# Layer-1 recurrence of a two-layer decoder: from pairs of tokens to quads with folded maps

**Profiler page.** One profiled execution on the slowest core, in us unless ns is written; L12 is line 12 of the kernel. 1 busy time (PEld: TensorE's weight loads), 2 busy tenths in 40 slices (PEclk: granted clock), 3 DMA queues, 4 the chain that ended last, 5 costly groups with the idle time before them and its releaser, 6 DMA issues.

```text
span 1531.1 us, 24680 instructions
## 1 busy us (share of the span) xinstructions
PE 1239.1 (81%) x8668; PEld 701.8 (46%) x8668; DVE 1037.7 (68%) x2987; ACT 642.8 (42%) x1314; POOL 462.8 (30%) x857
## 2 busy tenths in 40 slices
PE   4999999999999999798933694398627787777977
PEld 2344444444444443475622473256316565644521
DVE  5566666666664661214299789979998888956666
ACT  0255565565664656234202330132113444634555
POOL 2132322000000000000266456546563534422334
PEclk8699999999997999699977795689565756675876
DMA  3000000000000001122601520431250200010111
GB/s 102 15 3 17 17 19 2 17 2 18 2 17 2 2 1 57 45 69 69 145 14 42 117 83 0 99 80 36 64 95 6 68 1 8 1 70 7 63 63 70
DMA packets 64859, 61.49 MB, mean 40 GB/s; under 512 B 6449, under 2 KB 51537, under 8 KB 63553
## 3 DMA queue, kind: packets, MB, share of 16 engines
q1 hardware_dynamic: 56424, 44.83, 11.5%
q10 hardware_dynamic: 8312, 15.09, 3.3%
HBM read 45.62 MB, written 8.45 MB: 35 GB/s over the span
## 4 chain that ended last, share of the span: by engine, by line
DVE 29%; PE 19%; issue 4%; ACT 2%; SPq 2%; POOL 2%; DMA 1%; ACTq 0%; POOLq 0%; DVEq 0%
DVE terms L1075 6%; DVE terms L1080 5%; DVE hist L1083 4%; DVE sums L1078 3%; PE st_bank L786 3%; PE st_bank L776 2%; PE pv_bank L776 2%; DVE x_sb L845 1%; SPq L992 1%; PE st_bank L1379 1%; DVE dots L1037 1%; DVE o_seq L1120 1%; DVE mx L1460 1%; PE st_bank L1727 1%; DVE p L1455 1%
## 5 line engine op out<-in xcount | busy, mean ns | idle before, releaser
L644 ACT ACTIVATE probs<-st_bank 128x512 f32<-128x512 f32 (+3 forms) x576 | 271.7, 524 | 213.8 <-PE st_bank L471 212.5
L471 PE MATMUL st_bank<-q_t,k_t 32*128 32x512 f32 (+4 forms) x1152 | 311.3, 577 | 0.3 <-ACT probs L644 0.2
L451 PE MATMUL smax_bank<-k_t,q_t 32*128 32x512 f32 (+3 forms) x490 | 181.1, 573 | 6.6 <-DMA k_t<-qk_f 5.8
L495 PE MATMUL pv_bank<-probs,v_aug 128*32 128x256 f32 (+5 forms) x2048 | 158.6, 383 | 2.4 <-ACT heads_T L656 1.8
L471 PEld LDWEIGHTS st_bank<-q_t,k_t 32*128 32x128 f32 (+1 forms) x1152 | 105.5, 181 | 99.5 <-ACT probs L644 50.9
L451 PE MATMUL mix_bank<-k_t,q_t 32*128 32x512 f32 (+3 forms) x270 | 142.1, 607 | 0.0
L451 PE MATMUL st_bank<-k_t,q_t 32*128 32x512 f32 (+3 forms) x264 | 136.7, 599 | 0.1
L786 PEld LDWEIGHTS st_bank<-down,hidden 128*128 128x128 f32 x1024 | 120.8, 195 | 19.3 <-issue 11.9
L669 POOL TENSOR_SCALAR sdev<-meanvar 128x4 f32<-128x4 f32 x24 | 5.7, 237 | 404.8 <-DVE meanvar L546 404.8
L786 PE MATMUL st_bank<-down,hidden 128*128 128x128 f32 x1024 | 121.2, 278 | 5.2 <-DVE x_sb L845 5.2
L1075 DVE TENSOR_TENSOR terms<-hist,by_state 128x96 f32<-128x96 f32 x255 | 110.8, 435 | 6.0
(11 more groups left out here) (377 smaller groups left out, 2654.6 us busy)
## 6 DMA issues: line engine op xcount, KB each, us to landing
seqs<-scr_seq SPq DMA_DIRECT2D x40, 256.0 KB, 7.1
w_all<-scr_w SPq DMA_DIRECT2D x8, 1024.0 KB, 5.6
up<-in_up ACTq DMA_DIRECT2D x28, 256.0 KB, 2.9
down<-in_down ACTq DMA_DIRECT2D x28, 256.0 KB, 3.2
scr_seq<-dense SPq DMA_DIRECT2D x24, 256.0 KB, 2.4
q_t<-qk_f SPq DMA_DIRECT2D x32, 64.0 KB, 2.1
k_t<-qk_f SPq DMA_DIRECT2D x16, 73.6 KB, 2.2
x_sb<-in_x SPq DMA_DIRECT2D x4, 256.0 KB, 2.6
```

Of the source, the lines that this page charges most:

```text
L451: m = pe.matmul(to[:, 0:w], q_t[at, g, qt * P:(qt + 1) * P], k_t[at, g, 0:w], start=True, stop=True)
L471: pe.matmul(score_banks[u % 3][0:kn, 0:T - q0], k_t[at, g, k0:k0 + kn], q_t[at, g, q0:T], start=True, stop=True).then_inc(a.st, 1)
L495: m = pe.matmul(pv_bank[32 * j:32 * j + 32, q0 + at:q0 + at + w], v_aug[0:kn, kt, 4 * g + j, :], probs[0:kn, (2 * v + j // 2) % NPR, j % 2 ...
L644: act.activation(probs[0:kn, q % NPR, k, 0:T - q0], score_banks[u % 3][0:kn, 0:T - q0], ACT.Exp).then_inc(a.ex, 1)
```

**Timings so far.**

| what | value |
|---|---|
| time, median of 3 (lowest to highest) | 1527.88 us (1527.18 to 1529.12) |
| profiled execution: its own time / its span | 1532.92 us / 1531.1 us |
| busy: PE, DVE, ACT, POOL | 1239.1, 1037.7, 642.8, 462.8 us |
| mean granted PE clock over the span | 0.826 |
| first step of the recurrence starts / last starts | 758.3 us / 1344.8 us |
| 758 to 900 us (chunk 0): DVE, PE, POOL busy of 142 us | 124.3, 76.4, 80.1 us |
| 900 to 1035 us: DVE, PE, POOL busy of 135 us | 118.0, 86.6, 73.6 us |
| 1250 to 1346 us (chunk 3, with cross-attention): DVE, PE, POOL busy of 96 us | 81.9, 72.9, 37.9 us |

**Reference program.**

```python
def step(S, ins):
    r_t, w_t, k_t, v_t, a_t, b_t = ins
    Sa = jnp.einsum('bhvk,bhk->bhv', S, a_t)
    S = S * jnp.exp(w_t)[:, :, None, :] + Sa[..., None] * b_t[:, :, None, :] + v_t[..., None] * k_t[:, :, None, :]
    o = jnp.einsum('bhvk,bhk->bhv', S, r_t)
    return (S, o)
_, o = jax.lax.scan(step, S0, (tm(r), tm(w), tm(k), tm(v), tm(a), tm(b)))
```

**Patch.** DVE's step covers Q = 4 tokens. Ahead of the recurrence the maps of tokens 2, 3 and 4 of each quad are folded into those of the tokens before: for j = 2, 3, 4 POOL multiplies k and b of the earlier tokens with a, r and w of the later ones, PE sums the products over a head, DVE adds the folded part (`pool_fold`, `pe_fold`, `dve_fold`), and ScalarE keeps the sums with r (`act_fold`). This is done on the whole chunk in the layout before the trip through DRAM, and two more arrays (`aw`, `cds`) make that trip. In the recurrence, POOL makes the four products of v and k of each quad and leaves them as four separate terms; DVE's last instruction of a step sums 9 terms (before: 4). The output of the first three tokens of a quad is a sum of 14 products instead of 8 and a separate addition. `dve_dots`, `pool_pairs_a`, `pool_pairs_b` and `pool_outputs` are gone. The order of the work is written anew around it.

```diff
-HB, PB = 16, 8
+HB, Q = 16, 4
+QB = HB // Q
...
+            sp.wait_ge(r.kept, per(c, 5, V_ + 1))
+            leave(V_)
+            sp.wait_ge(r.wp, per(c, 3, 3))
+            leave(R_)
+            sp.dma_start(scr_aw[c].rearrange("b r x -> r b x"), aw.rearrange("p (b g) x -> p b (g x)", b=B)).then_inc(r.scr, 16)
+            sp.wait_ge(r.upd, per(c, 3, 3))
+            leave(K_)
+            leave(B_)
+            sp.wait_ge(r.cd, per(c, 3, 3))
+            sp.dma_start(scr_cd[c].rearrange("b h x -> h b x"),
+                         cds[0:P:DH, :, :].rearrange("p (b g) x -> p b (g x)", b=B)).then_inc(r.scr, 16)
             sp.wait_ge(r.scr, per(c, 96, 96))
...
+        def pool_fold(pool, c, j):
+            if j == 2:
+                pool.wait_ge(r.kept, per(c, 5, 4))
+                pool.wait_ge(r.unit, per(c, 2, 2))
+            else:
+                pool.wait_ge(r.upd, per(c, 3, j - 2))
+                pool.wait_ge(r.rdot, per(c, 3, j - 2))
+            pool.tensor_tensor(products_of(0, j - 1), ys(j - 1), over_ys(token(A_, j), j - 1), ALU.mult).then_inc(r.pr, 1)
+            pool.tensor_tensor(products_of(768, j - 1), ys(j - 1), over_ys(token(R_, j - 1), j - 1), ALU.mult).then_inc(r.rp, 1)
+            pool.tensor_tensor(ys(j - 1), ys(j - 1), over_ys(token(W_, j), j - 1), ALU.mult).then_inc(r.yw, 1)
...
+            pool.tensor_tensor(aw[:, :, j - 1], token(A_, j), token(W_, j - 1), ALU.mult)
+            pool.tensor_tensor(token(R_, j - 1), token(R_, j - 1), token(W_, j - 1), ALU.mult)
+            pool.tensor_tensor(aw[:, :, Q] if j == Q else token(W_, j), token(W_, j), token(W_, j - 1), ALU.mult).then_inc(r.wp, 1)
...
+        def dve_fold(dve, c, j):
+            dve.wait_ge(r.dot, per(c, 3, j - 1))
+            for rows, by in halves(j - 1, DOTS[j]):
...
+                m = dve.scalar_tensor_tensor(out=part, in0=by.rearrange("p (g x) -> p g x", x=2 * j - 2), scalar=float(DH),
+                                             in1=col.unsqueeze(2).to_broadcast([P, col.shape[1], 2 * j - 2]), op0=ALU.mult, op1=ALU.mult)
+            m.then_inc(r.tmp, 1)
+            dve.wait_ge(r.tmp, per(c, 3, j - 1))
+            dve.wait_ge(r.yw, per(c, 3, j - 1))
+            dve.tensor_tensor(ys(j - 1), ys(j - 1), products_of(0, j - 1), ALU.add).then_inc(r.upd, 1)
...
+            wide = [P, QB, Q, I, DH]
+            pool.tensor_tensor(terms[:, buf, :, 2 * Q + 1:3 * Q + 1, :, :],
+                               v_of(blk).rearrange("p i (q j) -> p q j i", j=Q).unsqueeze(4).to_broadcast(wide),
+                               seq_of(blk, K_).rearrange("p k (q j) -> p q j k", j=Q).unsqueeze(3).to_broadcast(wide), ALU.mult).then_inc(r.vk, 1)
...
-                dve.tensor_tensor(terms[:, buf, s, 0:3, :, :], prev.unsqueeze(1).to_broadcast([P, 3, I, DH]),
-                                  by_state[:, buf, :, :, s].unsqueeze(2).to_broadcast([P, 3, I, DH]), ALU.mult).then_inc(r.prod, 1)
+                g = n % (P // Q)
+                by = seq_aw[c % 2][:, :, (Q + 1) * g:(Q + 1) * g + Q + 1].rearrange("p k j -> p j k")
+                wide = [P, Q + 1, I, DH]
+                dve.tensor_tensor(terms[:, buf, q, 0:Q + 1, :, :], prev.unsqueeze(1).to_broadcast(wide),
+                                  by.unsqueeze(2).to_broadcast(wide), ALU.mult).then_inc(r.prod, 1)
...
-                dve.tensor_reduce(sums[:, buf, s, :, :], terms[:, buf, s, 0:2, :, :], AX.X, ALU.add).then_inc(r.sum, 1)
+                dve.tensor_reduce(sums[:, buf, q, :, :], terms[:, buf, q, 0:Q, :, :], AX.X, ALU.add).then_inc(r.sum, 1)
...
+                dve.tensor_tensor(terms[:, buf, q, Q + 1:2 * Q + 1, :, :], sums[:, buf, q, :, :].unsqueeze(3).to_broadcast(wide),
+                                  seq_of(blk, B_)[:, :, Q * q:Q * q + Q].rearrange("p k j -> p j k").unsqueeze(2).to_broadcast(wide),
+                                  ALU.mult).then_inc(r.outer, 1)
...
-                dve.tensor_reduce(hist[:, buf, s, :, :], terms[:, buf, s, 2:6, :, :].rearrange("p x i k -> p i k x"), AX.X,
+                dve.tensor_reduce(hist[:, buf, q, :, :], terms[:, buf, q, Q:3 * Q + 1, :, :].rearrange("p x i k -> p i k x"), AX.X,
...
             dve_rec_units(dve, 0)
-            dve_add0(dve, 1, 1)
-            dve_add0(dve, 1, 2)
-            dve_dots(dve, 0)
+            for e in (1, 2, 3):
+                dve_fold(dve, 0, e + 1)
+                dve_add0(dve, 1, e)
...
-                dve_steps(dve, c, 0, 4)
-                dve_add0(dve, c + 1, 3)
-                dve_steps(dve, c, 4, 12)
+                dve_steps(dve, c, 0, 8)
                 dve_add0(dve, c + 1, 4)
...
+                dve_steps(dve, c, 68, 76)
+                dve_fold(dve, c + 1, 2)
+                dve_steps(dve, c, 76, 84)
                 if second:
...
                     dve_route0_logits(dve, c + 2)
...
+                dve_fold(dve, c + 1, 3)
+                dve_steps(dve, c, 84, 92)
+                dve_fold(dve, c + 1, 4)
```

More of the change, by code:

```diff
@@ L164, in decoder @@
         pick_out = sr("pick_out", [P, 2 * B, P])
-        seqs = sr("seqs", [P, 2, 5, DH, P])
-        seq_v = sr("seq_v", [P, 2, DH // 2, P])
-        xs = sr("xs", [P, 2, B, P + 1])
[L168 to L174, removed]
-        state0 = sr("state0", [P, DH // 2, DH])
[L176 to L181, removed]
+        seqs, seq_aw, seq_cd, seq_v = [], [], [], []
+        for n in range(2):
+            seqs.append(sr(f"seqs_{n}", [P, 3, DH, P]))
+            seq_aw.append(sr(f"seq_aw_{n}", [P, DH, P // Q * (Q + 1)]))
+            seq_cd.append(sr(f"seq_cd_{n}", [P, P // Q, 18]))
+            seq_v.append(sr(f"seq_v_{n}", [P, DH // 2, P]))
+        xs = sr("xs", [P, 2, B, P + 1])
+        cds = sr("cds", [P, T // Q, 18])
+        state0 = sr("state0", [P, DH // 2, DH])
+        hist = sr("hist", [P, 2, QB, DH // 2, DH])
+        terms = sr("terms", [P, 2, QB, 3 * Q + 1, DH // 2, DH])
+        sums = sr("sums", [P, 2, QB, Q, DH // 2])
+        o_prod = sr("o_prod", [P, 2, QB, Q, DH // 2, DH + 6])
         o_seq = sr("o_seq", [P, 2, DH // 2, P])
@@ L872, in decoder @@
         r = signals("rec", "init load edge xx mixed proj kept sq raw n2 n2f n2s inv spread unit scr seq "
-                    "dprod dots kbd rows vkp vk prod sum outer step wr oprod osum omore oadd oscr oT mean cen osq var sd oinv ospread on gn gated bias wo res", at=norm_turn("r"))
+                    "pr rp yw wp dot tmp upd rdot cd vk prod sum outer step oprod osum oscr oT mean cen osq var sd oinv ospread on gn gated bias wo res", at=norm_turn("r"))
         rec_loads = [(w1a[:, :, :], "w1a"), (mix1[:, :], "mix1"), (bo1a[:, :], "bo1a"), (gn_w[:, :], "gn_w"), (gn_b[:, :], "gn_b"),
@@ L917, in dve_rec_mix @@
             dve.wait_ge(ln.xT, r.at(c) + 1)
+            if c and 0 in which:
+                dve.wait_ge(r.rdot, 3 * c)
             for n in which:
@@ L976, in sp_rec, with leave @@
             span = slice(c * P, (c + 1) * P)
[L977 to L981, removed]
-                sp.dma_start(scr_seq[n].rearrange("b r t -> r b t")[:, :, span], tiles(dense[:, n, :])).then_inc(r.scr, 16)
+            def leave(n):
+                sp.dma_start(scr_seq[n].rearrange("b r t -> r b t")[:, :, span], tiles(dense[:, n, :])).then_inc(r.scr, 16)
@@ L983, in sp_rec @@
             sp.wait_ge(r.scr, per(c, 96, 96))
             if c >= 2:
[L986 to L992, removed]
+                sp.wait_ge(r.osum, (c - 1) * NB)
@@ new lines, in sp_rec @@
+            for half in range(2):
+                to = slice(64 * half, 64 * half + 64)
+                for n in (V_, K_, B_, R_):
+                    rows = scr_seq[n].rearrange("b (h k) t -> (b h) k t", h=H)
+                    if n == V_:
+                        sp.dma_start(seq_v[c % 2][to], rows[:, 4 * half:4 * half + 4, span]).then_inc(r.seq, 16)
+                    else:
+                        sp.dma_start(seqs[c % 2][to, PLACE[n], :, :], rows[:, :, span]).then_inc(r.seq, 16)
+                sp.dma_start(seq_aw[c % 2][to], scr_aw[c].rearrange("b (h k) x -> (b h) k x", h=H)).then_inc(r.seq, 16)
+                sp.dma_start(seq_cd[c % 2][to].rearrange("p g x -> p (g x)"), scr_cd[c].rearrange("b h x -> (b h) x")).then_inc(r.seq, 16)
@@ new lines, in decoder, with ys, token, over_ys @@
+        YS = slice(K_, B_ + 1, B_ - K_)
+        flat = xi[:, :, :].rearrange("p n t -> p (n t)")
+        aw = sq[:, :, :].rearrange("p n t -> p (n t)")[:, 0:T // Q * (Q + 1)].rearrange("p (g x) -> p g x", x=Q + 1)
+        def ys(j):
+            return dense[:, YS, :].rearrange("p y (g q) -> p g y q", q=Q)[:, :, :, 0:j]
+        def token(n, j):
+            return dense[:, n, :].rearrange("p (g q) -> p g q", q=Q)[:, :, j - 1]
+        def over_ys(col, j):
+            return col.unsqueeze(2).unsqueeze(3).to_broadcast([P, T // Q, 2, j])
@@ new lines, in products_of, with halves @@
+        def products_of(first, j):
+            return flat[:, first:first + 2 * j * T // Q].rearrange("p (g y s) -> p g y s", y=2, s=j)
```

(154 more changed lines are left out.)

143 lines of the change are left out of this document (60 added, 83 removed).

**Forecast.** DVE was taken to bound the kernel almost everywhere between 758 and 1346 us. Some 83 us less DVE work, less 27 for experts, 21 at the start and 8 to 10 of waits, left about 26: 1502 us, between 1458 and 1540.

**Effect.** New time over old: 0.9892, so faster.

| what | before | after |
|---|---|---|
| time, median of 10 runs each (lowest to highest) | 1528.92 us (1520.22 to 1535.04) | 1512.53 us (1506.17 to 1517.27) |
| ratio, 95% interval | | 0.9892 (0.9871 to 0.9914) |
| profiled execution: its own time / its span | 1532.92 / 1531.1 us | 1510.49 / 1508.7 us |

What follows compares the result with a forecast made beforehand.

Steps and rivals of the forecast that it cites:

- The quad: DVE's four step instructions in the recurrence: 2.24 us per four tokens instead of 2.99, so 128 of them save 95 us.
- The long sum: DVE's sum over 288 elements in a four-token step: 660 ns, by the slope from the 373 to the 602 ns row.
- the short one: DVE's sum over 128 elements in a four-token step: about 300 ns, between the 220 and the 373 ns rows.
- The two multiplications: DVE's products in a step, grown to 160 and 128 elements: 625 and 530 ns, at 3 ns an element.
- Output sums and folds on DVE: Extra DVE work: about 12 us for longer output sums and, an estimate, 18 us for the folds of three chunks.
- Experts: Recurrence while experts are worked: PE needs 7.1 us per expert, so about 136 of 512 tokens gain nothing, some 27 us.
- Start: Ahead of chunk 0's first step: its folds, three rounds through POOL, PE and DVE between experts, cost about 21 us.
- Waits for the folds in the other chunks: Chunks after chunk 0: DVE waits some 8 to 10 us in all for POOL's folds, queued behind its output products.
- Together: DVE's work in the recurrence falls by some 83 us; after losses to experts, start and fold waits about 26 us remain.

**Why the prediction was right, and where its terms were off.**

The direction and the range held: 1502 us forecast, 1512.5 measured, a gain of 26 us forecast and 16.4 measured. In part that is luck, since terms were off both ways. The main cause of the small gain is shown: folding k and b costs about 50 us. With that folding left out in all four chunks the kernel took 1459.9 us, 0.957 of the time before, against 0.989 with it. So the four-token step without the folding is worth some 66 us by the times, 60 in the traces from the end of the norms on, and the folding, without which the result is not right, takes most of that back. (Without the folds the cross-attention also had its old place in the order again, so some of the 13.9 us that came off in the second half of chunk 2 belong to the order that the folds forced.) A second loss is in the traces: a faster DVE waits more for PE. With the folding left out DVE still waited 75 us between the first and the last step, 35 before.

- **The quad, 2.24 us forecast, 2.08 measured.** The long sum (660 forecast, 649 ns) and the short one (300, 286 ns) held. The two multiplications were put at 625 and 530 ns by a slope of 3 ns an element between two means; they took 517 and 512, 16 us less over 128 quads, to the good. The slope is the step that failed. Those means held delays by GpSimd: sorted by whether a GpSimd instruction ran at the same time, the multiplications that met none took 273, 330, 377 and 426 ns in the median at 64, 96, 128 and 160 elements, 1.6 ns an element; those that met one took 399, 486, 686 and 619 in the mean.
- **Output sums and folds on DVE, 12 and 18 us.** The output sums grew from 676 to 1077 ns, 13 us over 32 blocks; the folds of three chunks took about 14 us of DVE. Both about right.
- **Experts: two quads gain nothing over 136 tokens, 27 us.** PE's pace as a limit was right, the place and the size were not. In the first halves of chunks 1 and 2 the additions of the experts do follow each other in 6.7 to 7.3 us, PE's pace, as they did before (6.9 to 7.8). Elsewhere they come 4.7 to 5.8 us apart, but for one at 7.1. At the start PE had run ahead while DVE waited for the first step, and then stood still for 10.6 us itself:

```profile
774.18 10.26 PE L785 MATMUL st_bank<-down,hidden 128*128 128x128 f32 x64 [10.60 <-DVE x_sb L844]
```

The first half of chunk 0, with four experts in it, shrank by 12.8 us, and DVE's wait for the experts rose from 7.4 to 10.7 us only. The larger waits for PE came where the forecast had none: in the second half of chunk 2 and in chunk 3, with the cross-attention, DVE waits 45.6 us even with the folding left out (5.5 of them for the little that is left of it), 16.8 before.

- **Start, 21 us.** Right: from the end of the norms to the first step it is 52.1 us instead of 27.8, 24.3 more. With the folding of k and b left out for chunk 0 alone it was 36.3 us, and the time was 0.980 of before.
- **Waits for the folds in the other chunks, 8 to 10 us.** Too small, and looked for in the wrong place. DVE's own wait for a fold was 5 us at the end of chunk 2, but there the query and the first scores of the cross-attention stand behind the folds, with waits of 4.0 and 12.3 us (4.8 for the first scores before); with the folding of the last chunk left out and the old order, that half chunk was 13.4 us shorter. In chunks 0 and 1 a half chunk with folds takes 9.5 and 9.9 us more than without: nearly 5 us of instructions, the rest slower multiplications and waits.
- **Together,** from the end of the norms on: DVE's work and gaps fell by 98 us (83 forecast), its waits rose by 60 (37 forecast with the experts), the start by 24 (21 forecast). What follows the recurrence took 5.6 us more (none forecast), but that is no more than scatter: it took 186.9 to 193.9 us in six traces with quads and 185.9 and 193.7 in two with pairs.

That sum gives 8 us where the medians give 16.4. The two traces are one execution each, and which part of the rest belongs to which stretch is open. Ahead of the recurrence, in the same work, the two traces with pairs took 9 to 15 us longer than the six with quads, at a mean granted clock of 0.94 against 0.95 to 0.96; so a part of the measured gain may be the clock's and not the recurrence's.

A theory that holds in places only: that PE and no longer DVE sets the time. The chain of waits suggests it (PE 31%, DVE 11%; before, DVE 29%, PE 19%). But with the step's last sum shortened, 72% of the steps' saving came off the recurrence in the changed kernel, and 71% in the kernel before. What was kept back in the changed kernel went into the wait for the experts (10.7 to 19.3 us), and almost nothing passed in the first halves of chunks 1 and 2 and at the end of chunk 2. A chain names one way back through the waits; it doesn't say what a shorter step is worth.

The slower multiplications agree with the Trainium skill, SBUF — State Buffer, section Who interferes with whom: by it a DVE instruction with two SBUF inputs contends with a GpSimd instruction that reads SBUF, and a tensor_reduce doesn't on trn2. The trace agrees: the multiplication of 160 elements took 335 to 442 ns where no GpSimd instruction ran and up to 1432 where one did, the sum of 288 elements 633 to 678 ns with or without.

**What to carry to other kernels.**

Folding several steps of a recurrence into one makes the chain shorter and the preparation longer; price the preparation where it stands ahead of the first step and where other work waits behind it, not by its busy time (here 14 us of DVE in three chunks, about 50 us in the end). Shortening one engine's work also exposes the waits for the others: look for them half chunk by half chunk, since the whole stretch can pass on the same share and hide that some places pass none. Moving additions from DVE to GpSimd is not free even when GpSimd has time to spare (busy 253 of 549 us here): adding up the four products on GpSimd saved DVE 21 us in one instruction and cost it 12 us in two others.

**What the runs showed of the hardware that was not expected.**

The sum with a strided innermost dimension (128 bytes from term to term) took 373 ns for 4 terms of 32 elements, 429 for 5, 485 for 6 and 649 for 9, 1.7 to 1.8 ns an element, but only 221 ns for 2 terms, where the same slope would have given some 260. That is the price of a contiguous sum of 64 elements (220 ns); contiguous, 128 elements took 286 ns, 1.0 ns an element more.

The durations of DVE's multiplications spread widely and those of its sums hardly at all (changed kernel; min, median, max ns). The spread is GpSimd's: the 67 first multiplications that met no GpSimd instruction took 335 to 442 ns, the 60 that met one 396 to 1432.

```profile
L1135 DVE TENSOR_TENSOR terms<-hist,seq_aw x127: 335/430/1432, 771.3 to 1315.3; 128x160 f32<-128x160 f32 x127
```

```profile
L1145 DVE TENSOR_REDUCE hist<-terms x128: 633/649/678, 770.6 to 1316.5; 128x32 f32<-128x288 f32 x128
```
